# Two cross-attention layers on one core: scores from stacked query halves, one contraction a head, with the stacking done by DMA

## The edit

- Scores: a head's queries are stacked on 96 partitions as high, low, high (32 each), its keys as high, high, low. One matmul of 77 columns over 96 partitions makes a head's scores; a unit is eight such matmuls.
- Queries: ScalarE evicts a query projection twice, to f16 (high) and to f32; GpSimd subtracts the one from the other to give the low half, which VectorE made before. Transfers then stack the halves: 12 a pair of projections, 24 a block and layer.
- Keys are stacked by transfers into a DRAM tensor at the start, and the current batch's keys and values are fetched by transfers (`renew_keys`, `renew_values`) where ScalarE copied them before.
- The output bias is folded into layer 0's values (and taken back out of layer 1's query bias), so GpSimd's addition `bias_x1` goes.
- x is loaded to two alternating buffers, without the copy from `xnew` to `xin`; x1, zT and the last norm's tile have buffers of their own. The loop runs two rounds an iteration, and the plan of projections and transposes over the 16 steps is another.

```diff
-    plan = {(0, 0): ("cT2", "wo1"), (0, 1): ("xT3", "wo2"), (0, 2): ("cT3", "qb0"), (0, 3): (None, "wo3"),
-            (0, 4): (None, "qb1"), (0, 5): (None, "qb2"), (0, 6): (None, "qb3"), (0, 7): ("zT0", "zT1"),
-            (1, 0): ("zT2", "zT3"), (1, 1): (None, "qa0"), (1, 2): (None, "qa1"), (1, 3): ("cT0", "qa2"),
-            (1, 4): (None, "wo0"), (1, 5): ("cT1", "qa3"), (1, 6): ("xT0", "xT1"), (1, 7): ("xT2", None)}
+    plan = {0: (None, "qb0"), 1: ("cT3", "qb1"), 2: (None, "qb2"), 3: (None, "qb3"), 4: ("zT0", "wo2"),
+            5: ("zT1", "zT2"), 6: ("zT3", "wo3"), 7: ("xT0", "xT1"), 8: (None, "qa0"), 9: ("xT2", "qa1"),
+            10: (None, "qa2"), 11: ("cT0", "qa3"), 12: (None, "xT3"), 13: ("cT1", "wo0"), 14: (None, "wo1"),
+            15: ("cT2", None)}
...
+    SEGS = (HI, LO, HI)
+    KSEGS = (HI, HI, LO)
+    SK = len(SEGS) * HD
...
+            def stack_keys(l):
+                q = LAYERS.index(l)
+                sp.wait_ge(s_khigh, KC * (q + 1))
+                sp.wait_ge(s_klow, KC * (q + 1))
+                for j in range(GH):
+                    for seg, i in enumerate(KSEGS):
+                        src = k_all[l][HD * j:HD * (j + 1), i].rearrange("p b g c -> p b (g c)")
+                        sp.dma_start(k_stack[l][HD * seg:HD * (seg + 1), :, GK * j:GK * (j + 1)], src) \
+                            .then_inc(s_kst[l], 16)
+
+            def stack_queries(l, b, pair):
+                if not exists(b):
+                    return
+                kind = "qb" if l else "qa"
+
+                if isinstance(b, int) and exists(b - 1):
+                    sp.wait_ge(s_scores, unit(l, b - 1, 6 + pair))
+                for part in (HI, LO):
+                    if part == HI:
+                        sp.wait_ge(s_high, SPLIT.done(kind, 2 * pair + 1, b))
+                    else:
+                        sp.wait_ge(s_qlow, QUERY.done(kind, 2 * pair + 1, b))
+                    for seg in range(len(SEGS)):
+                        if SEGS[seg] != part:
+                            continue
+                        for j in range(GH):
+                            h = 8 * pair + 2 * j
+                            sp.dma_start(q_stack[l][HD * seg:HD * (seg + 1), h:h + 2, :],
+                                         q_st[part][HD * j:HD * (j + 1), 2 * pair:2 * pair + 2, :]) \
+                                .then_inc(s_stack[l][pair], 16)
...
             def round_(m):
+                renew_values(1, m - 1)
+                stack_queries(1, m - 1, 0)
+                renew_keys(1, m - 1)
+                if not is_int(m, -1):
+                    load(m + 2, 0)
                 store(m - 2, 0)
-                keep(m + 1, 0)
+                stack_queries(1, m - 1, 1)
                 store(m - 2, 1)
...
+            def query_low(kind, b, t):
+                if exists(b):
+                    pool.wait_ge(s_qfull, QUERY.done(kind, t, b))
+                    pool.tensor_tensor(q_st[LO][:, t, :], q_full[t % 2][:], q_st[HI][:, t, :], ALU.subtract) \
+                        .then_inc(s_qlow, 1)
...
             def make_scores(layer, b, u, in_bank):
-
                 t, half = u // 2, u % 2
                 n = unit(layer, b, u)
+                if u == 0:
+                    pe.wait_ge(s_kn[layer], b * 16 + 16)
                 if u < 2:
-                    pe.wait_ge(s_low, MISC.done("qb" if layer else "qa", 2 * u + 1, b))
-                    if u == 0:
-                        pe.wait_ge(s_kv[layer], b * RENEWALS + GH)
+                    pe.wait_ge(s_stack[layer][u], b * STACKED + STACKED)
...
                 for g in range(2):
-                    for r, (i, j) in enumerate(((HI, HI), (HI, LO), (LO, HI))):
-                        mm = pe.matmul(scores[:, half, g, 0:GK], q[i][:, 2 * half + g, t * P:(t + 1) * P],
-                                       k_now[layer][:, j, 2 * half + g, :], start=(r == 0), stop=(r == 2))
+                    for j in range(GH):
+                        mm = pe.matmul(scores[:, half, g, j * C:(j + 1) * C],
+                                       q_stack[layer][0:SK, 8 * half + 2 * j + g, t * P:(t + 1) * P],
+                                       k_now[layer][0:SK, j * GK + (2 * half + g) * C:j * GK + (2 * half + g + 1) * C],
+                                       start=True, stop=True)
                 mm.then_inc(s_scores, 1)
...
                 if kind in bias_col:
-                    act.activation(dst, src, ACT.Identity, bias=cols[:, bias_col[kind], t:t + 1]).then_inc(s_high, 1)
+                    n = QUERY.done(kind, t, b)
+                    bias = cols[:, bias_col[kind], t:t + 1]
+                    act.activation(dst, src, ACT.Identity, bias=bias).then_inc(s_high, 1)
+                    if not is_int(n, 2):
+                        act.wait_ge(s_qlow, n - 2)
+                    act.activation(q_full[t % 2][:], src, ACT.Identity, bias=bias).then_inc(s_qfull, 1)
```

More of the change, by code:

```diff
@@ L31, with __init__, __add__, __sub__ @@
 HI, LO = 0, 1
-X0, X1 = 0, 1
+class At:
+    def __init__(self, k, c):
+        self.k, self.c = k, c
+    def __add__(self, n):
+        return At(self.k, self.c + n)
+    def __sub__(self, n):
+        return At(self.k, self.c - n)
+    def __mul__(self, n):
+        return self.k * (2 * n) + self.c * n
+    def __floordiv__(self, n):
+        return (self.k * 2 + self.c) // n
+def parity(b):
+    return (b if isinstance(b, int) else b.c) % 2
+def of_parity(b, n):
+    return (b // 2 + 1) * n if isinstance(b, int) else b.k * n + (b.c // 2 + 1) * n
 class Order:
@@ L184, in unit, with unit_at @@
         if layer == 0:
[L185 to L196, removed]
+            return u + 1 if isinstance(b, int) and b == 0 else b * STEPS + (u + 1 - UNITS)
+        return b * STEPS + (u + 1 + (UNITS if isinstance(b, int) and b == BLOCKS - 1 else STEPS))
+    def unit_at(m, s):
+        if s < 0:
+            m, s = m - 1, s + STEPS
+        elif s >= STEPS:
+            m, s = m + 1, s - STEPS
+        layer, u = divmod(s, UNITS)
+        return (layer, m - layer, u) if exists(m - layer) else None
     ctx = ExitStack()
@@ L245, in build @@
         rstd = sb("rstd", [P, TILES])
+        shift = sb("shift", [P, TILES])
         stat2 = sb("stat2", [P, TILES, 6])
         mv2 = sb("mv2", [P, TILES, 2])
+        rstd2 = sb("rstd2", [P, TILES])
+        shift2 = sb("shift2", [P, TILES])
         eps = sb("eps", [P, B])
         zero = sb("zero", [P, B])
+        minus_half = sb("minus_half", [P, B])
         idle_dve = sb("idle_dve", [P, 1])
[L251 to L259, removed]
+        s_x = [[sem(f"x_loaded{i}{t}") for t in range(TILES)] for i in range(2)]
         s_stored = [sem(f"stored{t}") for t in range(TILES)]
@@ L263, in build @@
         s_low = sem("low_taken")
+        s_qfull = sem("query_taken")
+        s_qlow = sem("query_low_made")
+        s_stack = [[sem(f"q_stacked{l}{pair}") for pair in range(2)] for l in range(2)]
+        s_kn = [sem(f"keys_now{l}") for l in range(2)]
+        s_vn = [sem(f"values_now{l}") for l in range(2)]
         s_scores = sem("scores_made")
@@ L306, in build @@
         s_bias0 = sem("query_bias_made")
-        s_bq0 = sem("query_bias_taken")
-        s_place = sem("values_placed")
+        s_bias1 = sem("output_bias_turned")
+        s_bq = sem("query_bias_steps")
+        s_place = [sem(f"values_placed{l}") for l in range(2)]
+        s_kst = [sem(f"keys_stacked{l}") for l in range(2)]
         s_crs = sem("context_rstd_steps")
         s_bks = sem("small_columns")
-        w_raw = [x1, x1b]
+        w_raw = x1
         RAW = (0, 1, 0, 1, 0, 1, 1)
@@ L356, in build @@
                 places.append((h, s + h - a, lo - h * C, hi - h * C, lo - P * j))
+        STACKED = 16 * GH * len(SEGS)
         def bank_of(kind, t, b):
             steps = plan_of(b + where[kind, t]).items()
-            u = next((u for (_, u), (at_a, _) in steps if at_a == f"{kind}{t}"), None)
-            if u is not None:
-                return scores[:, (u + 1) % 2, 0, :]
+            s = next((s for s, (at_a, _) in steps if at_a == f"{kind}{t}"), None)
+            if s is not None:
+                return scores[:, (s + 1) % 2, 0, :]
             return turned[:, 1, :] if in_turned(kind, t, b) else misc[:]
@@ new lines, in store, with place @@
+            def store(b, t):
+                if not exists(b):
+                    return
+                dst = out_v[b * TILES + t] if isinstance(b, int) else out_v[bass.ds(b * TILES + t, 1)].squeeze(0)
+                sp.wait_ge(s_fin, b * (2 * TILES) + 2 * (t + 1))
+                sp.dma_start(dst, cf[:, t, :]).then_inc(s_stored[t], 16)
+            def place(l):
+                q = LAYERS.index(l)
+                sp.wait_ge(s_vhigh, B * (q + 1))
+                sp.wait_ge(s_vlow, B * (q + 1))
+                for h, s, a, b, p0 in places:
+                    src = vst[a:b, h, :, :, :, :].rearrange("p b i half v -> p b (i half v)")
```

(218 more changed lines are left out.)

501 lines of the change are left out of this document (181 added, 320 removed).

## What the kernel has to compute

```python
def _L0(x, xf):                       # layer 0
    xn = layernorm(x, gamma_x, beta_x)
    fn = layernorm(xf, gamma_f, beta_f)
    q, k, v = xn @ Wq, fn @ Wk, fn @ Wv            # split into 16 heads of 32
    attn = jnp.einsum('bthd,bnhd->btnh', q, k) * scale
    w = jax.nn.softmax(attn, axis=2)
    return x + jnp.einsum('btnh,bnhd->bthd', w, v).reshape(Bb, Tt, Dd)

def _L1(query, key_value):            # layer 1
    Q, K, V = query @ Wq.T + bq, key_value @ Wk.T + bk, key_value @ Wv.T + bv
    attn = jax.nn.softmax(einsum('bhqd,bhkd->bhqk', Q, K) / np.sqrt(D_K), axis=-1)
    context = einsum('bhqk,bhkd->bhqd', attn, V)
    x = context @ W_o.T + b_o + query
    return layernorm(x) * ln_gamma + ln_beta

x = _L0(x, ctx_1024)
x = _L1(x, ctx_1024)
```

## The kernel as it stood

| | |
|---|---|
| time, median of 3 runs (lowest to highest) | 1251.25 us (1250.33 to 1252.81) |
| profiled execution's own time, and its span | 1251.44 us, 1249.2 us |
| PE busy | 1146.1 us (92%) |
| DVE busy | 1080.9 us (87%) |
| ACT busy | 787.8 us (63%) |
| POOL busy | 477.5 us (38%) |
| chain that ended last | PE 65%, DVE 17%, issue 7%, ACT 3%, SPq 2%, DMA 2% |
| DMA | 61.88 MB, mean 50 GB/s |
| granted TensorE clock, mean | 0.985 |

### Profiler output for the unedited kernel

How to read it: one execution, slowest core, us unless ns; L and a number is a source line. 1 busy time by engine, 2 the same in 40 slices (tenths; PEclk the granted TensorE clock), 3 DMA queues, 4 the chain that set the end, 5 groups by cost and what they waited for, 6 DMA issues and landing times.

```text
span 1249.2 us, 29726 instructions
## 1 busy us (share of the span) xinstructions
PE 1146.1 (92%) x9968; PEld 779.2 (62%) x9968; DVE 1080.9 (87%) x2372; ACT 787.8 (63%) x1407; POOL 477.5 (38%) x783
## 2 busy tenths in 40 slices
PE   5857899999999999999999999999999999999795
PEld 3534566666666666666666666666666666666553
DVE  5757899989989999998989989998989989888866
ACT  3345666767666676767666676767666676766542
POOL 5302313526252433525252443525352343515242
PEclk9979999999999999999999999999999999999997
DMA  6353010202011020202011020202011020100001
GB/s 218 60 101 128 27 60 14 90 9 76 25 42 50 25 76 8 92 8 76 17 50 50 19 81 8 92 8 74 18 46 55 17 84 9 61 10 27 10 18 43
DMA packets 53620, 61.88 MB, mean 50 GB/s; under 512 B 24085, under 2 KB 24597, under 8 KB 53577
## 3 DMA queue, kind: packets, MB, share of 16 engines
q1 hardware_dynamic: 53577, 61.31, 15.7%
HBM read 26.44 MB, written 16.78 MB: 35 GB/s over the span
## 4 chain that ended last, share of the span: by engine, by line
PE 65%; DVE 17%; issue 7%; ACT 3%; SPq 2%; DMA 2%; DVEq 0%; POOL 0%; POOLq 0%; ACTq 0%
PE misc L597 24%; PE misc L705 13%; PE scores L725 11%; PE turned L735 7%; PE heads_out L753 7%; DVE xT L1092 4%; DVE probT L1127 3%; PE scores L691 3%; DVE top L1112 3%; DVE prob L1120 3%; SPq L394 2%; DVE x L1149 1%; DMA xin<-xnew 1%; DVE rden L1135 1%; ACT probT L907 1%
## 5 line engine op out<-in xcount | busy, mean ns | idle before, releaser
L597 PE MATMUL misc<-xT,w_q 128*128 128x512 f16 x1476 | 345.4, 379 | 11.4 <-DVE xT L1092 9.9
L725 PE MATMUL scores<-k_now,q_all 128*128 128x308 f16 x1536 | 246.9, 297 | 26.8 <-DVE xT L1092 17.4
L907 ACT ACTIVATE probT<-turned 128x384 f16<-128x384 f32 (+1 forms) x512 | 194.2, 433 | 110.2 <-PE turned L735 109.6
L597 PEld LDWEIGHTS misc<-xT,w_q 128*128 128x128 f16 x1476 | 142.8, 98 | 159.5 <-DVE xT L1092 14.7
L1127 DVE TENSOR_TENSOR probT<-turned,probT 128x384 f16<-128x384 f32 (+1 forms) x512 | 235.8, 461 | 3.4 <-ACT probT L907 3.4
L902 ACT ACTIVATE prob<-prob 128x616 f32<-128x616 f32 x256 | 184.7, 722 | 52.5 <-DVE prob L1120 52.0
L1120 DVE TENSOR_TENSOR prob<-scores,top 128x616 f32<-128x616 f32 x256 | 203.5, 795 | 12.4
L735 PE MATMUL turned<-ident,prob 128*128 128x128 f32 x1280 | 184.5, 275 | 25.3 <-DVE probT L1127 22.4
L1112 DVE TENSOR_REDUCE top<-scores 128x8 f32<-128x616 f32 x256 | 199.8, 780 | 2.0 <-PE scores L725 1.7
L735 PEld LDWEIGHTS turned<-ident,prob 128*128 128x128 f32 x1280 | 151.5, 141 | 71.6 <-ACT prob L902 17.3
L753 PE MATMUL heads_out<-v_now,probT 128*128 128x66 f16 (+1 forms) x3840 | 183.6, 199 | 4.2 <-DVE zc L1149 2.7
(11 more groups left out here) (118 smaller groups left out, 1329.2 us busy)
## 6 DMA issues: line engine op xcount, KB each, us to landing
xnew<-x SPq DMA_DIRECT2D x64, 256.0 KB, 2.7
xin<-xnew SPq DMA_DIRECT2D x64, 256.0 KB, 2.7
result<-zc SPq DMA_DIRECT2D x64, 256.0 KB, 2.0
x1b<-w_turned SPq DMA_DIRECT2D x2, 1024.0 KB, 9.2
x<-w_turned SPq DMA_DIRECT2D x1, 1024.0 KB, 6.8
x<-wk SPq DMA_DIRECT2D x1, 1024.0 KB, 8.6
x1b<-wv SPq DMA_DIRECT2D x1, 1024.0 KB, 5.1
x<-wq SPq DMA_DIRECT2D x1, 1024.0 KB, 5.3
```

Of the source, the lines that this page charges most:

```text
L597: mm = pe.matmul(dst, w[a][:, k, g * P:(g + 1) * P], act[b][:, k, :], start=(n == 0), stop=(n == 3 * KC - 1))
L725: mm = pe.matmul(scores[:, half, g, 0:GK], q[i][:, 2 * half + g, t * P:(t + 1) * P], k_now[layer][:, j, 2 * half + g, :], start=(r == 0), ...
L907: act.activation(probT[HI][u % 2][:, a:z], turned[:, part, 0:z - a], ACT.Copy).then_inc(s_phigh, 1)
```

## On the chip

About level: a run takes 0.42% more time than it did.

The changed kernel takes 1254.71 us (1253.85 to 1258.27, 7 runs) where the kernel before took 1250.29 us in the same comparison: a ratio of 1.0042, 95% interval 1.0027 to 1.0057. It is slower by 0.4%; some 107 us less had been forecast.

What follows compares the result with a forecast made beforehand. TensorE was taken to bound the steady rounds (63.55 of 66 us busy), VectorE close behind; 7.2 x 16 = 115 us off and some 7 us more at the start gave 1143 us, range 1105 to 1190.

Steps and rivals of the forecast that it cites:

- TensorE bounds the rounds, so 7.8 us less of it are about 7.2 us less a round.: Steady rounds: shorter scores save TensorE 7.8 us a round, 0.6 us is given back; 115 us off in all.
- Some 7 us more at the start.: Kernel start: 24 key-stacking issues join the chain and add some 7 us.
- The stacking in the steady rounds: 48 transfers a round at 0.47 us an issue; a pair lands after 8.3 us, about two steps of three left.
- The strongest slower way: Stacking transfers issue at 0.87 us, TensorE waits 4 us twice a round, about 1270 us; slower overall given 0.10.
- the room that was assumed: ScalarE trades copies for second evictions, GpSimd takes eight subtractions for four additions; both keep room.

## Looking back

### Why the prediction was wrong

**The outcome.** The change was forecast to bring 1250 us down to 1143 us and took 1254.7 us, 112 us more than forecast. The main cause is the steady rounds: they got 3.2 us shorter each, not 7.2 us, which is 41 us in all where 115 us had been summed up, 74 us of the miss. Two smaller ones come on top: the loop, now two rounds long, cost 24 us, which had not been counted, and the start was 20.5 us later instead of 7 us (13 us of the miss). The ledger, from the profiled spans: with the rounds written out the changed kernel's 13 steady rounds took 875.3 us against 916.4 us (-41.1), its start 217.5 us against 197.0 us (+20.5), its end the same 135.8 us, so the span was 1228.6 us against 1249.2 us; the loop added 24.0 us, to 1252.6 us.

**"TensorE bounds the rounds, so 7.8 us less of it are about 7.2 us less a round."** This is the step that failed by most: 16 x 7.2 = 115 us became 13 x 3.2 = 41 us (the ledger has the first and last rounds in the start and the end). The relief itself was sized rightly: the score matmuls take 7.2 us a round instead of 15.3 us, 8.1 us less. What failed is the step from there to the round. TensorE's busy time, in which overlapping matmuls count once, fell from 68.08 to 62.02 us a round, 6.1 us, and VectorE's from 63.95 to 58.45 us, but the round fell from 70.5 to 67.3 us only: TensorE's idle time rose from 2.4 to 5.3 us. A busy share of 96% over a round was read as "bounds every step". The waits show what it stood for. TensorE's own waits over twelve rounds of the kernel before, then of the changed one with its rounds written out:

```profile
PE turned L735 <- DVE probT L1127: 11.6, 24, 0.8
PE scores L725 <- DVE xT L1092: 11.6, 36, 0.5
PE misc L597 <- DVE xT L1092: 5.1, 12, 0.4
```

```profile
PE turned L760 <- DVE probT L1115: 14.1, 29, 0.8
PE misc L727 <- DVE xT L1082: 9.7, 12, 0.8
PE misc L624 <- DVE xT L1082: 9.3, 12, 0.8
PE misc L727 <- DVE zT L1082: 9.3, 12, 0.8
PE scores L748 <- DVE cT L1082: 8.9, 12, 0.7
PE scores L748 <- DVE zT L1082: 4.1, 12, 0.3
PE scores L748 <- DVE xT L1082: 4.1, 12, 0.3
```

28 us became 59 us. All of them are for VectorE, most of them for a transposed tile that VectorE has yet to split. VectorE, in turn, stands in other steps. This is its wait for the turned probabilities over the same twelve rounds of the written-out kernel:

```profile
DVE probT L1115 <- ACT probT L912: 92.5, 108, 1.8
```

That is 7.7 us a round, nearly all of it in the eight steps behind a projection of the queries; in the kernel before, this wait came to 0.2 us in twelve rounds. The query subtractions that VectorE did in these steps are gone, and ScalarE evicts a query twice before it evicts the turned probabilities that VectorE needs next. One such step, VectorE and then ScalarE:

```profile
430.22 0.56 DVE L1115 TENSOR_TENSOR probT<-turned,probT 128x384 f16<-128x384 f32 x1 [0.78 <-ACT probT L912]
```

```profile
428.54 0.69 ACT L890 ACTIVATE q_st<-misc,cols 128x512 f16<-128x512 f32 x1 [1.05 <-PE misc L624]
429.13 0.68 ACT L893 ACTIVATE q_full<-misc,cols 128x512 f32<-128x512 f32 x1
429.70 0.77 ACT L912 ACTIVATE probT<-turned 128x384 f16<-128x384 f32 x2
```

TensorE works through these steps without a wait (in the next round from 459.9 to 478.7 us, over four of them). So the two engines take turns: where tiles are transposed VectorE comes last, where queries are projected TensorE does, and what VectorE was spared fell in steps where it wasn't last. In the kernel before, with two thirds of the score matmuls taken away and nothing else, 5.8 us less busy time of TensorE gave 2.7 us a round and 1212 us; with the queries' subtractions shortened too, 65.8 us a round and 1176 us. So in the old order of work, and without any of the change's costs, both reliefs gave 4.7 us a round. That is 2.5 of the 4.0 us by which the forecast was too high. The change got another 1.5 us less, with less work on VectorE. Whether its plan (transposes side by side) or the second evictions cost this was not tried and stays open; TensorE's waits point to the transposed tiles.

**Two rounds an iteration were taken as free.** The prediction did not speak of them. The kernel before, with only its loop made two rounds long, went from 1249.2 to 1269.1 us; the changed kernel, with its rounds written out, from 1254.7 to 1230.4 us. At each of the five jumps back TensorE and VectorE stand for some 3 us, and the clock is at the lower level behind every one, for about 3 to 7 us. The five rounds with a jump were 21.0 us longer together than the others.

**"Some 7 us more at the start."** The term was sized too small: 20.5 us. The key stacking was counted, but not that in the first two blocks the stacked queries have no steps of other units to hide behind. The first 24 issues take 16.2 us and TensorE stands 5.1 and 8.0 us for them (6.4 us before the same two units in the kernel before). Block 1's issues stood behind a load that waits for block 0's last tile, and TensorE stood 12.7 and 4.8 us for them; issuing them earlier brought the time from 1230.4 to 1220.9 us. The start was still 10.8 us longer than in the kernel before; how that divides among key stacking, query stacking and TensorE's lower granted clock there (0.66 against 0.83 from 60 to 80 us) was not tried. The end has such waits too, which the forecast did not have: with the rounds written out TensorE stands 1.4, 3.6 and 6.4 us for the transfers of the last rounds, and the end is as long as in the kernel before (135.8 us) in spite of its shorter scores.

**The stacking in the steady rounds was right.** Issues were put at 0.47 us and are 0.59 us; a pair takes 7.5 us and lands 2.0 us later, and no steady round waits for one. The strongest slower way, issues of 0.87 us that make TensorE wait twice in every round, did not come about; that the time ended above the kernel before, as this way would have had it, has the other causes above.

**GpSimd and ScalarE had the room that was assumed:** they were busy for 33.0 and 43.9 us of a round of 67.3 us. Room over a round didn't keep ScalarE's second evictions out of VectorE's way within a step, though.

### What to carry to other kernels

When an engine is at 96% and the next at 91% of a steady stretch, price a relief of the first by the steps in which it is really last, not by its sum: here 5.8 us less gave 2.7 us. Look at the length of a loop's body like at any other cost: where doubling the body raised the bytes of the instruction queues from 0.57 to 1.92 MB, each jump back cost some 3 us on TensorE and VectorE, and writing the rounds out was worth 24 us of 1255. A transfer put between producer and consumer needs its room at the start and the end too, where the pipeline is short (here waits of up to 12.7 and 6.6 us), and its place in the issuing queue ahead of loads that wait for late work.

### What the runs showed of the hardware

- A jump back in a body of two rounds made TensorE stand for 2.7 to 3.4 us, and VectorE for 2.5 to 2.8 us at the same moment; a round with the jump of a one-round body was 0.1 us or less longer than one without. The instruction queues moved 1.92 MB instead of 0.57 MB. The five rounds with a jump were together 20.6 us (kernel before) and 21.0 us (changed kernel) longer than the others, more than the five gaps (16.0 and 14.3 us), with TensorE's clock at 0.50 for about 3 to 7 us behind each.
- An issue of a 64 KB transfer from 32 partitions took 0.59 us on SyncE, longer than that of a 256 KB load from 128 rows (0.36 us in the kernel before); 24 in a row took 16.2 us.
- GpSimd's subtraction of 128x512 took 1.17 us where VectorE's, reading PSUM, took 0.75 us.
